# Spreading the first MLP products among the units of the last two aggregations, in a two-layer graph network kernel

## The edit

All engines get a new fixed order of their instructions from one list schedule. In layer 1 the stages of TensorE are cut in blocks: W1 of chunk 0 is spread among the units of aggregation 2; W1 of chunk 1 and W2 of chunk 0 among those of aggregation 3. W2 of chunks 1 to 3 changes its order of tiles and blocks too. W2 of chunk 0 has banks 6 and 7 alone. In layer 0 more tiles are scaled (14 for 6), 48 products for 32 are direct, units are cut and ordered anew, and other units go to GpSimd. On VectorE the additions, statistics and normalisations of the outputs are moved one by one.

```diff
-SCALED = (0, 1, 2, 3, 4, 5)
+SCALED = (0, 1, 2, 3, 4, 5, 6, 7, 8, 9, 10, 11, 12, 13)
...
-POOL_S = (1, 3, 5)
+DVE_S_HI = ((), (), (4, 5, 6, 7), ())
+POOL_S_LO_OF = ((), (), (), (1, 3, 5))
...
+OUT_BANK = ((6, 7, 6, 7), (0, 1, 6, 7), (0, 1, 6, 7), (4, 5, 2, 3))
...
@@ vector engine, end of its order @@
-            add_out(6)
-            for n in range(7, len(OUT_STEPS)):
-                add_out(n)
-                normalise_out(n - 1)
-            normalise_out(len(OUT_STEPS) - 1)
...
+            add_out(14)
+            gather_out(7)
+            out_row_stats(14)
+            gather_out(8)
+            add_out(15)
+            out_row_stats(15)
+            gather_out(9)
+            normalise_out(6)
+            normalise_out(7)
+            normalise_out(8)
+            normalise_out(9)
...
@@ tensor engine, functions @@
-            def aggregate2(c, u):
+            def high2(c, u):
                 unit = ("b", c, u)
                 if u == 0 and c < 2:
                     pe.wait_ge(summed, (13, 15)[c])
                 elif u == 0:
                     pe.wait_ge(agg_lo, (1, 3)[c - 2])
...
+            def low2(c, u):
+                unit = ("b", c, u)
                 wait_own_lo(unit)
+                low = ring_view(unit_lo, unit)
...
-            def times_w1(c):
-                pe.wait_ge(agg_lo, c + 1)
+            def times_w1(c, h):
+                n = c * HK + h
+                if h == 0:
+                    pe.wait_ge(agg_lo, c + 1)
+                if n == 0:
+                    pe.wait_ge(w1_lo, 1)
+                    pe.wait_ge(summed, NT)
+                if n >= 2:
+                    pe.wait_ge(h_ready, n - 1)
...
+            def wait_out_bank(c, i):
+
+                t = TPC * c + i
+                if t == 0:
+                    pe.wait_ge(w2_lo, 1)
...
+                if OUT_BANK[c][i] < 2:
+                    pe.wait_ge(agg_lo, min(c + 3, NJ))
+                users = [u for u in range(t) if OUT_BANK[u // TPC][u % TPC] == OUT_BANK[c][i]]
+                if users:
+                    pe.wait_ge(out_added, users[-1] + 1)
...
@@ tensor engine, its order from aggregation 2 @@
-            pe.wait_ge(w1_lo, 1)
-            pe.wait_ge(summed, NT)
-            times_w1(0)
-            for u in range(UPC):
-                aggregate2(2, u)
-                if u == 1:
-                    sum_squares(0)
-                if u == 2:
-                    spread_rms(0)
-            times_w1(1)
-            chunk_times_w2(0)
-            for u in range(UPC):
-                aggregate2(3, u)
-            times_w1(2)
-            chunk_times_w2(1)
-            times_w1(3)
-            chunk_times_w2(2)
...
+            high2(2, 0)
+            low2(2, 0)
+            times_w1(0, 0)
+            times_w1(0, 1)
+            high2(2, 1)
+            low2(2, 1)
+            times_w1(0, 2)
+            times_w1(0, 3)
+            high2(2, 2)
+            low2(2, 2)
+            times_w1(0, 4)
+            times_w1(0, 5)
+            high2(2, 3)
+            low2(2, 3)
+            times_w1(0, 6)
+            times_w1(0, 7)
+            high2(2, 4)
+            low2(2, 4)
+            high2(2, 5)
+            low2(2, 5)
+            sum_squares(0)
+            high2(2, 6)
+            low2(2, 6)
+            spread_rms(0)
+            high2(2, 7)
+            low2(2, 7)
+            times_w1(1, 0)
+            times_w1(1, 1)
+            high2(3, 0)
+            low2(3, 0)
+            high2(3, 1)
+            low2(3, 1)
+            times_w1(1, 2)
+            times_w1(1, 3)
+            times_w2(0, 0, range(0, 5))
+            high2(3, 2)
+            low2(3, 2)
+            times_w1(1, 4)
+            times_w1(1, 5)
+            times_w2(0, 0, range(5, 8))
+            times_w2(0, 1, range(0, 2))
+            high2(3, 3)
+            low2(3, 3)
+            times_w1(1, 6)
+            times_w1(1, 7)
+            times_w2(0, 1, range(2, 7))
+            high2(3, 4)
+            low2(3, 4)
+            times_w2(0, 1, [7])
+            times_w2(0, 2, range(0, 4))
+            high2(3, 5)
+            low2(3, 5)
+            times_w2(0, 2, range(4, 8))
+            times_w2(0, 3, [0])
+            high2(3, 6)
+            low2(3, 6)
+            times_w2(0, 3, range(1, 6))
+            sum_squares(1)
+            high2(3, 7)
+            low2(3, 7)
+            times_w2(0, 3, range(6, 8))
+            spread_rms(1)
+            for h in range(0, 8):
+                times_w1(2, h)
```

More of the change, by code:

```diff
@@ L417, in activate, with split_w1 @@
[L417 to L426, removed]
+            def split_w1():
+                act.wait_ge(w1_in, 16)
+                act.copy(w1s[:, 0, :, :], w1_raw[:, 1, :, :]).then_inc(w1_hi, 1)
@@ L546, in _ @@
[L546 to L563, removed]
+            split_hi("b", 2, 3)
+            hidden(0, 0)
+            square(0, 0)
+            hidden(0, 1)
+            square(0, 1)
+            split_hi("b", 2, 4)
+            hidden(0, 2)
+            hidden(0, 3)
+            split_hi("b", 2, 5)
+            hidden(0, 4)
+            square(0, 4)
+            hidden(0, 5)
+            square(0, 5)
@@ new lines, in _ @@
+            for h in range(2, 5):
+                split_s_hi(0, h)
+            split_hi("b", 3, 2)
+            activate(0, 5)
+            activate(0, 6)
+            hidden(1, 2)
+            activate(0, 7)
+            hidden(1, 3)
+            for h in range(5, 8):
+                split_s_hi(0, h)
+            split_hi("b", 3, 3)
+            split_hi("b", 3, 4)
+            square(1, 0)
+            square(1, 1)
+            split_hi("b", 3, 5)
+            hidden(1, 4)
+            hidden(1, 5)
@@ new lines, in _ @@
+            square(1, 4)
+            square(1, 5)
+            split_hi("b", 3, 6)
+            hidden(1, 6)
+            square(1, 6)
+            hidden(1, 7)
+            square(1, 7)
+            split_hi("b", 3, 7)
+            split_agg(3)
+            activate(1, 0)
+            hidden(2, 0)
+            square(2, 0)
+            hidden(2, 1)
+            square(2, 1)
+            hidden(2, 2)
+            activate(1, 1)
+            hidden(2, 3)
+            activate(1, 2)
+            hidden(2, 4)
@@ new lines, in _ @@
+            split_s_hi(1, 7)
+            square(2, 7)
+            hidden(3, 0)
+            square(3, 0)
+            activate(2, 0)
+            hidden(3, 1)
+            square(3, 1)
+            hidden(3, 2)
+            square(3, 2)
+            hidden(3, 3)
+            square(3, 3)
+            hidden(3, 4)
+            square(3, 4)
+            hidden(3, 5)
+            square(3, 5)
+            activate(2, 1)
+            activate(2, 2)
+            hidden(3, 6)
+            for h in range(3, 8):
+                activate(2, h)
@@ L607, in find_rstd, with add_square @@
                     .then_inc(rstd_ready, 1)
[L609 to L613, removed]
-                    else:
[L615 to L619, removed]
+            def add_square(c, h):
+                own = blocks_of(DVE_SQUARES, c, h)
+                if h in DVE_SQUARES[c]:
+                    pool.wait_ge(dve_squared, own)
+                else:
+                    pool.wait_ge(squared, c * HK + h + 1 - own)
+                if h == 1:
+                    first = blocks_of(DVE_SQUARES, c, 0)
+                    if 0 in DVE_SQUARES[c]:
+                        pool.wait_ge(dve_squared, first)
+                    else:
+                        pool.wait_ge(squared, c * HK + 1 - first)
+                else:
+                    pool.wait_ge(sq_added, c * (HK - 1) + h - 1)
+                pool.tensor_tensor(sq[c % 2][:, 0, :], sq[c % 2][:, 0, :], sq[c % 2][:, h, :], ALU.add)\
+                    .then_inc(sq_added, 1)
             def invert_rms(c):
@@ new lines, in add_out @@
+            def add_out(t):
+                half = 0
+                if t // TPC in WIDE:
+                    half = 1
+                    dve.wait_ge(out_half_added, 1 + sum(i // TPC in WIDE for i in range(t)))
+                else:
+                    dve.wait_ge(out_done, t + 1)
+                    dve.wait_ge(x1_biased, t + 1)
+                dve.tensor_tensor(x1[:, t, :], out_bank(t // TPC, t % TPC)[:, half * D:(half + 1) * D], x1[:, t, :],
+                                  ALU.add).then_inc(out_added, 1)
@@ new lines, in _ @@
+            lo("b", 3, 1)
+            for h in range(4):
+                scale(0, h)
+            split_agg(2)
+            for h in range(4, 7):
+                scale(0, h)
+            split_s_lo(0, 0)
+            scale(0, 7)
+            for h in range(1, 5):
+                split_s_lo(0, h)
+            lo("b", 3, 2)
+            for h in range(5, 8):
+                split_s_lo(0, h)
+            lo("b", 3, 3)
+            lo("b", 3, 4)
+            square(1, 2)
+            lo("b", 3, 5)
@@ new lines, in _ @@
+            add_out_half(0)
+            add_out(0)
+            out_row_stats(0)
+            square(1, 3)
```

(236 more changed lines are left out.)

886 lines of the change are left out of this document (463 added, 423 removed), and 29 rows, old and new, of tables (DIRECT, FIRST_UNITS, POOL_UNITS).

## The program it belongs to

```python
# layer 0
d_inv_sqrt = (adj.sum(-1) + 1e-5) ** -0.5
support = x @ W0
x1 = layernorm(x + d_inv_sqrt[:, None] * (adj @ (d_inv_sqrt[:, None] * support)) + bias0)
# layer 1
agg = eps * x1 + adj @ x1
h = agg @ W1 + b1                                  # H = 1024
h = silu(h * rsqrt(mean(h * h) + 1e-6) * rms_w)
y = layernorm(x1 + h @ W2 + b2)
```

## The kernel as it stood

| what | value |
|---|---|
| times of two runs | 319.43 and 338.66 us, median 329.05 |
| the profiled execution's own time | 318.71 us |
| its span, slowest core (all cores) | 316.4 us (315.2 to 316.4) |
| mean granted TensorE clock, all cores | 0.992 to 1.000 |
| TensorE busy | 301.7 us, 95% |
| VectorE, ScalarE, GpSimd busy | 216.8, 169.6, 163.3 us |
| TensorE busy in the first 10 us | 5.10 us |
| TensorE busy from 60 to 160 us | 10.00 us in each 10 us |
| TensorE busy, 160 to 170, 180 to 190, 210 to 220, 240 to 250, 260 to 270 us | 9.84, 9.11, 9.47, 9.69, 9.65 us |
| granted clock, 180 to 190 us | 0.83 |
| TensorE busy in the last 6 us | 1.64 us |

### Profiler output for the unedited kernel

The page is one execution under the profiler, slowest core; times in us unless marked ns, Lnnn a source line. Parts: engine busy times, 40 slices in busy tenths (PEclk is TensorE's granted clock), DMA queues, the critical chain, the costliest instruction groups (busy, mean ns, idle before and its releaser), DMA issues.

```text
span 316.4 us, 4403 instructions; the slowest of 8 cores (315.2 to 316.4 us)
## 1 busy us (share of the span) xinstructions
PE 301.7 (95%) x1632; PEld 261.0 (82%) x1632; DVE 216.8 (69%) x337; ACT 169.6 (54%) x252; POOL 163.3 (52%) x150
## 2 busy tenths in 40 slices
PE   3989999999999999999999989999999999999993
PEld 3867789999988888888887878887887888889993
DVE  0076689899988999965819239840269850992895
ACT  1344452754344565557509739993059481792730
POOL 1026494979396280402997973069005166068354
PEclk9999999999999999999999979999999999999999
DMA  7999999880000000072000000000000400000102
GB/s 179 306 347 314 326 347 329 284 262 33 2 1 2 0 2 0 1 208 59 0 2 0 0 0 3 0 0 0 2 0 0 166 35 0 2 1 2 67 33 99
DMA packets 7251, 27.01 MB, mean 85 GB/s; under 512 B 1088, under 2 KB 2880, under 8 KB 4928
## 3 DMA queue, kind: packets, MB, share of 16 engines
q1 hardware_dynamic: 7232, 26.75, 26.3%
HBM read 24.65 MB, written 2.10 MB: 85 GB/s over the span
## 4 chain that ended last, share of the span: by engine, by line
PE 70%; DMA 10%; POOL 8%; DVE 5%; ACT 2%; SPq 2%; issue 1%; POOLq 0%; ACTq 0%
PE bank L1211 15%; PE bank L1177 10%; DMA at<-adj_t 10%; PE bank L1217 8%; PE bank L1188 8%; POOL sq L618 5%; PE bank L1174 5%; PE bank L1279 4%; PE bank L1281 3%; PE bank L1275 3%; PE bank L1232 3%; PE bank L1230 3%; PE bank L1231 3%; DVE ring_lo L270 3%; PE bank L1265 2%; POOL ring_lo L270 2%
## 5 line engine op out<-in xcount | busy, mean ns | idle before, releaser
L355 ACT CAST ring_hi<-at 128x1024 fp32r<-128x1024 f32 (+2 forms) x56 | 56.4, 1015 | 59.1 <-PE bank L1217 31.9
L270 POOL TENSOR_TENSOR ring_lo<-at,ring_hi 128x1024 fp32r<-128x1024 f32 (+2 forms) x21 | 43.2, 2070 | 57.2 <-ACT ring_hi L355 57.2
L270 DVE TENSOR_TENSOR ring_lo<-at,ring_hi 128x1024 fp32r<-128x1024 f32 (+2 forms) x35 | 48.0, 1384 | 24.2 <-ACT ring_hi L355 24.0
L618 POOL TENSOR_TENSOR sq<-sq 128x512 f32<-128x512 f32 x28 | 39.7, 1419 | 32.8 <-ACT sq L415 27.5
L1211 PE MATMUL bank<-ring_hi,feat 128*128 128x512 f32 x224 | 56.3, 394 | 0.0
L739 DVE TENSOR_REDUCE deg_part<-at 128x128 f32<-128x2048 f32 x16 | 36.4, 2283 | 24.2 <-DMA at<-adj_t 24.2
L1211 PEld LDWEIGHTS bank<-ring_hi,feat 128*128 128x128 f32 x224 | 42.1, 189 | 8.7
L422 ACT ACTIVATE hid<-hid,rms_sb 128x512 f32<-128x512 f32 x32 | 21.3, 715 | 20.5 <-DVE hid L845 20.5
L1281 PE MATMUL bank<-w2s,s_lo 128*128 128x256 f32 x112 | 31.4, 281 | 0.0
L1217 PE MATMUL bank<-ring_lo,feat 128*128 128x512 f32 x112 | 30.9, 399 | 0.3 <-DVE ring_lo L270 0.3
L1177 PE MATMUL bank<-feat,ring_hi 128*128 128x512 f32 x104 | 27.2, 397 | 0.0
(11 more groups left out here) (89 smaller groups left out, 555.8 us busy)
## 6 DMA issues: line engine op xcount, KB each, us to landing
at<-adj_t SPq DMA_DIRECT2D x16, 1024.0 KB, 31.5
x<-x SPq DMA_DIRECT2D x4, 512.0 KB, 17.7
w_raw<-w SPq DMA_DIRECT2D x2, 1024.0 KB, 8.0
xt_raw<-xt SPq DMA_DIRECT2D x3, 512.0 KB, 9.0
y<-x SPq DMA_DIRECT2D x6, 256.0 KB, 2.5
w_whole<-w SPq DMA_DIRECT2D x1, 1024.0 KB, 6.1
xt_raw<-xt SPq DMA_DIRECT2D x2, 256.0 KB, 4.7
y<-x SPq DMA_DIRECT2D x4, 128.0 KB, 1.8
```

Of the source, the lines that this page charges most:

```text
L270: eng.tensor_tensor(ring_out(unit_lo, unit), unit_source(unit), ring_out(unit_hi, unit).bitcast(F32), ALU.subtract).then_inc(done, 1)
L355: act.copy(ring_out(unit_hi, unit), unit_source(unit)).then_inc(hi_ready, 1)
L618: pool.tensor_tensor(sq[c % 2][:, 0, :], sq[c % 2][:, 0, :], sq[c % 2][:, h, :], ALU.add)\
```

## Timing with the edit

The kernel now needs 1.9% more time.

The kernel after takes 325.68 us (median) against 318.94 us for the kernel before: a ratio of 1.0188, with a 95% interval from 1.0147 to 1.0228. The profiled execution took 327.14 us. It was forecast to be 2.5 us faster, and it is slower, by 6.7 us between the medians and by 6.0 (4.7 to 7.3) by the ratio.

A forecast was written before the change was run, and what follows sets the result against it. TensorE was taken to bound the kernel, busy for 301.67 of 316.4 us. The terms -1.4 + 1.1 - 1.2 - 1.6 + 0.6 gave -2.5 us on 319.4, so 317.0 us, range 312.5 to 321.5.

The forecast's parts named there:

- early idle time: TensorE from 20 to 50 us: more tiles scaled for direct products take back half of 2.8 us idle, 1.4 us.
- 16 more direct products: Layer 0: each direct product costs 0.07 us more than one in high and low parts, adding 1.1 us.
- The waits and the clock between the aggregations: Waits before W1 of chunk 0, for squares and before low units: 1.2 of 2.2 us back, plus 1.6 of clock.
- the clock term: After the first of the late waits the granted clock fell; without that pause 1.6 us come back.
- The later last normalisations: Kernel end: the last four tiles are normalised together after the last statistics, costing about 0.6 us with their stores.
- The danger that was named: Between chunks 2 and 3: split, squares and RMS spread each miss by a microsecond or two, clock falls; 323 us.
- and little else: Whole kernel: the change can win back only idle time between matmuls and the clock lost after it; total 2.5 us.

The follow-up runs named there:

- the kernel with the early root and the old end: Against the kernel before: W1 of chunk 0 spread, W2 of chunk 0 and chunk 1's root moved into aggregation 3, last stages in the old order; 321.96 us.
- the kernel with the late root: Against the early-root, old-end kernel: chunk 1's squares summed before unit 7 of aggregation 3, root spread after it, then the new kernel's order; 324.91 us.

## Afterwards

### Why the prediction was wrong

It forecast 317.0 us, 2.5 us faster. The kernel took 325.7 us against 318.9, a ratio of 1.0188 (1.0147 to 1.0228). The main cause is the new order of the stages behind the last aggregation, which take 6.3 to 7.1 us longer on every core.

**The terms that were counted came out near in size, some of them by luck.** Layer 0 was to gain 1.4 us of early idle time and to pay 1.1 us for 16 more direct products, 0.3 together; on core 1 the first aggregation starts at 121.7 us for 122.0, but over the eight cores the median is 0.4 us later. The waits and the clock between the aggregations were to give 2.8 us; from the first aggregation to W1 of chunk 2 TensorE of core 1 takes 124.0 us for 127.5, 3.5 less. But the 1.6 us of clock in the 2.8 had been read on core 4, and only cores 2 and 4 lost them: with the same wait of 0.9 us before it, the stretch from 180 to 190 us had a clock of 0.83 on these two and 1.00 on the other six. On core 1 the 3.5 us are 2.3 of idle time and 1.2 of products that follow each other more closely. The slowest of the other six cores spanned 316.0 us against core 4's 316.4, so the clock term alone could shorten the kernel by some 0.4 us and not by 1.6, an estimate from these spans. The later last normalisations were to cost 0.6 us; from the last product to the end it is 5.1 us for 4.7. The danger that was named, that two W1 blocks don't cover the split between chunks 2 and 3 and that the squares and the roots come late, did not come there: TensorE has no idle time between 60 and 260 us on that core.

**The step that failed is that the change can win back idle time and lost clock "and little else".** The sum has no term for TensorE's stages after aggregation 3, though the same change orders them anew; it put them at nothing without a reason. From W1 of chunk 2 to its last product TensorE of core 1 takes 68.2 us where it took 61.5 (67.8 to 68.6 for 61.4 to 61.5 over the cores): 6.7 us lost behind 3.8 won. That the order does it is shown by putting only the order of these last stages back, on all engines. With the same aggregations and the same date of chunk 1's root, they take 62.8 us in the old order and 66.2 in the new one, 3.4 more, both on cores at a clock of 1.00. At that clock the kernel after would be 5.0 us over the kernel before there (6.7 less the 1.7 below, an estimate), so the order by itself is two thirds of it.

**What the new order does.** Each chunk needs a root over its squares before VectorE, ScalarE and GpSimd can scale, activate and split it for W2. The old order spread the root of chunk 2 18.0 us after the start of W1 of chunk 2, with half of W2 of chunk 1 and all of W1 of chunk 3 still ahead of its use; the root of chunk 3 had two tiles of W2 of chunk 2 ahead. The new order spreads them 25.4 and 50.5 us after the start, the latter with three blocks left, and has ScalarE take a hidden block of chunk 3 before the last activations of chunk 2. TensorE waits 1.5 us for chunk 2, 1.9 and 0.3 for chunk 3 and 0.6 for chunk 1. In the 10 us from 300 us on the granted clock is 0.83, which costs 1.7 us. Waits and clock make 6.0 us; before there was one wait of 0.35 us, so 5.7 of the 6.7 us are accounted for and 1.0 has no name. In other kernels with the new order and 4.5 us of waits the clock stayed at 1.00 on some cores, with 67.0 to 67.1 us for these stages.

**How much is which.** With chunk 2's root and activations brought forward in the new order the wait for chunk 2 went, and another of 1.5 us for its squares came, since they were asked for too early. The waits for chunk 3, 2.4 us, stayed, and the last stages took 65.6 us, 2.8 more than in the old order with nearly the same wait for the squares. What is left lies in the rest of the new order, and that it is the late root of chunk 3 is read from these waits and not shown: a kernel with its root alone put forward was not run, and the tiles of W2 stand in another order too. The late root of chunk 1 was my first theory. It is the smaller part: 12.6 us earlier, it changed the last stages from 67.1 to 66.2 us.

**The slowest core.** Most cores lose 3 to 4 us, but the time is 6.7 longer, since the longest core spans 1 to 4 us above the median of the eight in the timed executions and 5.5 in the profiled one. The prediction summed one core and took the others to be alike. In the profiled execution this core waits 2.7 us in layer 0 for VectorE, whose four instructions ahead of the first row sums take 5.9 us for 2.7 on its neighbour while GpSimd works beside them; 3 us more go with a clock of 0.70 in the 10 us behind. My guess that GpSimd's last inversion of degrees, which stands behind the load of x and five additions, delays them failed: with the inversion put ahead of the additions all eight cores waited, 1.8 us each. What GpSimd does beside VectorE there decides on the wait. With the new layer 0 alone the kernel took 323.9 us against 323.1 on a chip with a lower clock, and none of its eight cores waited there. So how much of the slowest core's excess comes from layer 0 stays open.

The Trainium skill, page "SBUF — State Buffer", section "SBUF: two separate sides", says that VectorE and GpSimd share one pair of SBUF ports, which VectorE needs for some kinds of instruction, and that the instruction that takes the pair keeps it to its end while the other waits. The rows agree as to VectorE: the cast of one block took 1.51 us beside GpSimd's addition of squares and 0.42 alone. It is no reason for the 1.5 us wait for chunk 2 by itself: the kernel before has such a cast of 1.52 us too, and TensorE does not wait for it.

### What to carry to other kernels

When a schedule fills idle time early, read how long each later chain (sum, root, scale, activate, split) now has between its start and the first product that needs it, and compare that with the old order; the idle time that was filled was not the only cover. Sum the change for the stages behind it too, and down to the last product, above all where one generator orders every engine anew. With one program on eight cores ask which step has lost its slack, since the slowest core sets the time.

### What the runs showed of the hardware

VectorE's durations depend on what GpSimd does. Two subtractions and two additions of epsilon that took 2.7 us alone took 5.9 us; two such additions to the diagonal took 0.87, 1.85, 2.40 or 3.56 us; a cast of 128 x 512 took 0.42 or 1.51 us. A plan with one duration per instruction can't be kept there.

A wait can cost as much again in the clock, and need not. In the kernel after 2.7 us of idle time were followed by a granted clock of 0.70 for 10 us (3.0 us), and 2.3 us in two waits by 0.83 for 10 us (1.7 us). But with one wait of 1.6 to 1.7 us four cores of the kernel with the early root and the old end lost 1.7 us of clock, and the other four none; with 4.5 us of waits four cores of the kernel with the late root stayed at 1.00; and in the kernel before two cores of eight fell to 0.83 after the same wait of 0.9 us. What decides between them stays open. So a loss of clock that is read on one core is no safe gain for the kernel.

One more thing is of the kernel and not of the chip: a cut into other units changed the ring. With 37 units in layer 0 the last unit of aggregation 1 and the first of aggregation 2 fall in the same of four slots, with 40 they don't. In the old order all of W1 of chunk 0 stood between them and hid this. With W1 spread it cost 3.3 us.
